# Moving the splitting of MLP weights out of attention 0 into four other stages, with two smaller shifts in attention

### What does this kernel compute?

```python
# layer 0: B=2, C=288, H=16 heads of 18, FF=1152, fp32
h = modulate(layernorm(x), shift_msa, scale_msa)
x = x + gate_msa * attention(h, W_qkv, b_qkv, W_proj, b_proj)
h = modulate(layernorm(x), shift_mlp, scale_mlp)
x = x + gate_mlp * (gelu(h @ W_fc1 + b_fc1) @ W_fc2 + b_fc2)
# layer 1: the same attention, then
gate_logits = xf @ w_gate                       # xf: modulated norm of x
topk_logits, topk_idx = top_k(gate_logits, 2)
gates = softmax(topk_logits)
hmid = gelu(einsum('tc,ech->eth', xf, w1) + b1)     # 4 experts
eo = einsum('eth,ehc->etc', hmid, w2) + b2
x = x + g_mlp * einsum('te,etc->tc', cw, eo)        # cw: the gates, 0 for unused experts
```

### Which lines change?

A class `Splitter` takes over the splitting of a piece. The six pieces of layer 0 are loaded raw in the projection stage and split by GpSimd directly into the tiles that the MLP reads, with no trip through device memory. The 24 pieces of layer 1 are dealt out: 3 to qkv of layer 0, 8 to attention 0, 10 to the MLP, 3 to qkv of layer 1. In attention, a span's sums are inverted and spread one step later, and the router's columns of layer 1 come one group later, the first group taking only the router's rows.

```diff
+class Splitter:
+    def load(self, pool):
...
+        if n:
+            pool.wait_ge(self.piece_split, n)
...
+            nc.gpsimd.dma_start(raw[:], M.w1[e, k * P:(k + 1) * P]).then_inc(self.raw_in, 16)
...
+    def split(self, pool):
...
+        pool.wait_ge(self.raw_in, 16 * self.raw_loads)
+        if n >= len(self.wparts):
+            pool.wait_ge(done, 16 * self.outs[slot])
+        nc.gpsimd.tensor_copy(w[0:r, 0, 0:width], raw[0:r, 0:width]).then_inc(self.hi_split, 1)
+        pool.wait_ge(self.hi_split, n + 1)
+        at, lo = (W_LO, 0) if strips else (slice(0, P), 1)
+        nc.gpsimd.tensor_tensor(w[at, lo, 0:width], raw[at, 0:width], w[at, 0, 0:width].bitcast(F32), ALU.subtract
+                                ).then_inc(self.piece_split, 1)
+        self.next = n + 1
+        if self.next < len(self.pieces):
+            self.load(pool)
+        pool.wait_ge(self.piece_split, n + 1)
...
+            nc.gpsimd.dma_start(T.w1_scr[idx, :, HI + k], w[:, 0, :].bitcast(F32)).then_inc(done, 16)
+            nc.gpsimd.dma_start(T.w1_scr[idx, :, LO + k], w[:, 1, :].bitcast(F32)).then_inc(done, 16)
...
 def qkv_stage
+        S = Splitter(nc, T, pieces, raw, [sb("w_parts", [P, 2, FF], F32R)], sem)
...
         def _(pool):
+            S.load(pool)
...
             pool.wait_ge(v_filled, 4)
+            for _ in range(len(pieces)):
+                S.split(pool)
             for c in range(QK_CHUNKS):
-                pool.wait_ge(stored[c], 16 * pieces[c] * (HALVES + 1))
+                pool.wait_ge(stored[c], 16 * stores[c] * (HALVES + 1))
             load_group(pool, T, 0, T.QS0, T.KS0, group_in)
+            S.finish(pool)
             pool.wait_ge(group_in, LOADS)
...
-TURN_LEAD, COPY_LAG, RECIP_LAG, SPREAD_LAG = 3, 1, 3, 6
+TURN_LEAD, COPY_LAG, RECIP_LAG, SPREAD_LAG = 3, 1, 4, 7
...
 def attention_stage
             def router_columns(n):
-                if n == 0:
-                    router_rows()
+                if n == TILES:
                     pool.wait_ge(wp_gated, B)
...
-            side = len(splits) if splits else TILES + B * GPB
-            per_group = -(-side // (GROUPS - SLOTS + 1))
+            LATER = GROUPS - SLOTS + 1
 
             def side_work(g):
-                for n in range((g - SLOTS + 1) * per_group, min((g - SLOTS + 2) * per_group, side)):
-                    if splits:
-                        split_piece(n)
-                    else:
-                        router_columns(n)
+                n = g - SLOTS + 1
+                if pieces:
+                    for half in range(HALVES):
+                        if half:
+                            pool.wait_ge(scores_ready, (n * HALVES + half) * KT * HG)
+                        for _ in range(n * HALVES + half, len(pieces), LATER * HALVES):
+                            S.split(pool)
+                    return
+                if n == 0:
+                    router_rows()
+                last = (TILES + B * GPB) if g == GROUPS - 1 else n * GPB
+                for m in range((n - 1) * GPB if n else 0, last):
+                    router_columns(m)
...
 def project_stage
         def _(sp):
-            sp.dma_start(T.w1[:, 0:STK, :].bitcast(F32), T.w1_scr[E, :, 0:STK, :]).then_inc(weights_in, 16)
-            sp.dma_start(T.w1[0:STACK, STK, :].bitcast(F32), T.w1_scr[E, 0:STACK, STK, :]).then_inc(weights_in, 16)
-            sp.dma_start(T.w2[:].bitcast(F32), T.w2_scr[E]).then_inc(weights_in, 16)
+            for n, (kind, k) in enumerate(own_pieces):
+                if n >= 2:
+                    sp.wait_ge(piece_split, n - 1)
+                w = raw[n % 2]
...
+                    sp.dma_start(w[:], W.w1[0, k * P:(k + 1) * P]).then_inc(raw_in[n % 2], 16)
...
+        @block.gpsimd
+        def _(pool):
...
+                nc.gpsimd.tensor_copy(hi, src).then_inc(hi_split, 1)
+                pool.wait_ge(hi_split, n + 1)
+                nc.gpsimd.tensor_tensor(lo, rest, high.bitcast(F32), ALU.subtract).then_inc(piece_split, 1)
+            pool.wait_ge(piece_split, len(own_pieces))
...
 def mlp_stage
+            S.load(pool)
+            for n in range(len(pieces)):
+                if n:
+                    pool.wait_ge(h_ready, n * NBLK * NF // len(pieces))
+                S.split(pool)
+            S.finish(pool)
...
-        splits = [(layers[0], E, 0, kind, k) for kind in (1, 2) for k in range(KC)]
-        splits += [(layers[1], e, e, kind, k) for e in range(E) for kind in (1, 2) for k in range(KC)]
+        splits = [(layers[1], e, e, kind, k) for e in range(E) for kind in (1, 2) for k in range(KC)]
...
-                qkv_stage(nc, T, l, W)
-                attention_stage(nc, T, l, W, splits if l == 0 else [])
+                qkv_stage(nc, T, l, W, splits[21:24] if l else splits[0:3])
+                attention_stage(nc, T, l, W, [] if l else splits[3:11])
...
-                mlp_stage(nc, T, l, W, layers[1])
+                mlp_stage(nc, T, l, W, splits[11:21], layers[1])
```

More of the change, by code:

```diff
@@ L458, in load_group, with __init__, finish @@
             eng.dma_start(K[rows, :, :].bitcast(F32), heads[1, k, i]).then_inc(sem, 16)
+class Splitter:
+    def __init__(self, nc, T, pieces, raw, wparts, sem):
+        self.nc, self.T, self.pieces, self.raw, self.wparts = nc, T, pieces, raw, wparts
+        self.raw_in = sem("raw_in")
+        self.hi_split = sem("hi_split")
+        self.piece_split = sem("piece_split")
+        self.piece_out = [sem(f"piece_out{n}") for n in range(len(wparts))]
+        self.raw_loads, self.outs, self.next = 0, [0] * len(wparts), 0
+    def load(self, pool):
+        nc, raw, n = self.nc, self.raw, self.next
+        M, idx, e, kind, k = self.pieces[n]
+        if n:
+            pool.wait_ge(self.piece_split, n)
+        if kind == 2:
+            src = M.w2[e].rearrange("(f p) n -> p f n", p=P)[:, KC * k:KC * (k + 1), :]
+            nc.gpsimd.dma_start(raw[:, 0:KC * C].rearrange("p (f n) -> p f n", f=KC), src).then_inc(self.raw_in, 16)
+        elif k < FULL:
+            nc.gpsimd.dma_start(raw[:], M.w1[e, k * P:(k + 1) * P]).then_inc(self.raw_in, 16)
+        else:
+            for m in range(len(PARTS)):
+                nc.gpsimd.dma_start(raw[m * REST:(m + 1) * REST], M.w1[e, FULL * P:C]).then_inc(self.raw_in, 16)
+        self.raw_loads += len(PARTS) if kind == 1 and k == FULL else 1
+    def split(self, pool):
+        nc, T, raw, n = self.nc, self.T, self.raw, self.next
+        M, idx, e, kind, k = self.pieces[n]
+        slot = n % len(self.wparts)
+        w, done = self.wparts[slot], self.piece_out[slot]
+        strips = kind == 1 and k == FULL
+        r, width = (STACK if strips else P), (FF if kind == 1 else KC * C)
+        pool.wait_ge(self.raw_in, 16 * self.raw_loads)
[10 more added lines that the diff above has]
+        pool.wait_ge(self.piece_split, n + 1)
+        if strips:
+            nc.gpsimd.dma_start(T.w1_scr[idx, 0:STACK, STK], w[0:STACK, 0, :].bitcast(F32)).then_inc(done, 16)
+        elif kind == 1:
+            nc.gpsimd.dma_start(T.w1_scr[idx, :, HI + k], w[:, 0, :].bitcast(F32)).then_inc(done, 16)
+            nc.gpsimd.dma_start(T.w1_scr[idx, :, LO + k], w[:, 1, :].bitcast(F32)).then_inc(done, 16)
+        else:
+            nc.gpsimd.dma_start(T.w2_scr[idx, :, :, KC * k:KC * (k + 1), :],
+                                w[:, :, 0:width].rearrange("p a (f n) -> p a f n", f=KC).bitcast(F32)
+                                ).then_inc(done, 16)
+        self.outs[slot] += 2 if kind == 1 and not strips else 1
+    def finish(self, pool):
+        assert self.next == len(self.pieces)
+        for slot, done in enumerate(self.piece_out):
+            if self.outs[slot]:
+                pool.wait_ge(done, 16 * self.outs[slot])
@@ L461, with qkv_stage @@
 QK_BANKS = 3
-def qkv_stage(nc, T, l, W):
+def qkv_stage(nc, T, l, W, pieces):
     with ExitStack() as ctx:
@@ L473, in qkv_stage @@
         parts = [sb(f"qk_parts{c}", [CHUNK_HEADS * D, 2, BLK], F32R) for c in range(QK_CHUNKS)]
+        raw = sb("w_f32", [P, FF], F32)
+        S = Splitter(nc, T, pieces, raw, [sb("w_parts", [P, 2, FF], F32R)], sem)
         psT = banks("xT", KC)
@@ L488, in qkv_stage @@
         stored = [sem(f"stored{c}") for c in range(QK_CHUNKS)]
-        pieces = [len(chunk_pieces(c)) for c in range(QK_CHUNKS)]
+        stores = [len(chunk_pieces(c)) for c in range(QK_CHUNKS)]
         def hT_of(i):
@@ L513, in _ @@
             for c in range(QK_CHUNKS):
-                sp.wait_ge(stored[c], 16 * pieces[c] * (NBLK + 1))
+                sp.wait_ge(stored[c], 16 * stores[c] * (NBLK + 1))
         @block.gpsimd
         def _(pool):
+            S.load(pool)
             v = T.V[:].rearrange("p g k (j d) -> p (g k j) d", j=HG)
@@ L533, in _ @@
             for c in range(QK_CHUNKS):
-                act.sem_inc(stored[c], 16 * pieces[c])
+                act.sem_inc(stored[c], 16 * stores[c])
             norm_root(nc, act, N, 0)
@@ L545, in body @@
```

(86 more changed lines are left out.)

### What did one profiled run look like?

The page is one execution under the profiler, slowest core; times in us unless marked ns, Lnnn a source line. Parts: engine busy times, 40 slices in busy tenths (PEclk is TensorE's granted clock), DMA queues, the critical chain, the costliest instruction groups (busy, mean ns, idle before and its releaser), DMA issues. The chain is left out here.

```text
span 1623.9 us, 25041 instructions
## 1 busy us (share of the span) xinstructions
PE 1400.8 (86%) x8657; PEld 870.6 (54%) x8657; DVE 1092.9 (67%) x1859; ACT 798.2 (49%) x1537; POOL 647.2 (40%) x873
## 2 busy tenths in 40 slices
PE   4787988998899879987789899999977299999995
PEld 2563333333333458976633333333325299999995
DVE  3657878887797254446489889889926556656663
ACT  0441766766677552225327677677763233333331
POOL 0125767767720000001269999995004612112121
PEclk9995989998899989998859999999998599999998
DMA  7275577657720309003660222220019466767673
GB/s 187 63 201 99 137 190 166 179 174 174 178 90 3 136 10 292 1 1 95 187 103 11 47 46 46 46 47 3 3 61 356 145 204 189 238 189 236 187 234 77
DMA packets 93396, 204.22 MB, mean 126 GB/s; under 512 B 35846, under 2 KB 61384, under 8 KB 90028
## 3 DMA queue, kind: packets, MB, share of 16 engines
q1 hardware_dynamic: 59788, 121.26, 23.4%
q0 software_dynamic: 33488, 81.41, 22.5%
HBM read 131.56 MB, written 72.12 MB: 125 GB/s over the span
## 5 line engine op out<-in xcount | busy, mean ns | idle before, releaser
L958 DVE TENSOR_REDUCE att_neg_max<-att_for_max 128x1 f32<-128x1024 f32 x512 | 601.7, 1220 | 106.5 <-PE att_for_max L1033 103.8
L943 ACT ACTIVATE att_probs<-att_scores 128x512 f32<-128x512 f32 x1002 | 523.9, 606 | 262.3 <-PE att_scores L1072 261.8
L1083 PE MATMUL att_out<-att_probs,V 128*32 128x512 f32 x2048 | 283.9, 627 | 3.9 <-ACT att_probs L943 2.0
L1072 PE MATMUL att_scores<-att_QS,att_KS 56*128 56x512 f32 x618 | 235.1, 467 | 38.1 <-DMA att_QS<-att_neg_max_rows 21.2
L1033 PE MATMUL att_for_max<-att_KS,att_QS 54*128 54x512 f32 x640 | 247.8, 474 | 0.7 <-DVE att_neg_max L958 0.5
L1072 PEld LDWEIGHTS att_scores<-att_QS,att_KS 56*128 56x128 f32 x618 | 105.4, 192 | 205.1 <-ACT att_probs L943 140.9
L1033 PE MATMUL att_for_max<-KS,QS 54*128 54x512 f32 x384 | 165.9, 535 | 25.8 <-DVE att_neg_max L958 13.1
L1875 ACT ACTIVATE experts_gelu<-experts_proj,experts_b 128x256 f32<-128x256 f32 x171 | 81.3, 475 | 208.6 <-PE experts_proj L1944 185.4
L1944 PE MATMUL experts_proj<-experts_x_parts,w_parts 128*128 128x256 f32 (+1 forms) x1197 | 174.1, 286 | 1.4 <-DVE experts_x_parts L1669 1.4
L1823 POOL DMA_INDIRECT sums_of_experts<-experts_y,experts_rows x38 | 61.3, 1613 | 260.0 <-DVE experts_y L1705 254.2
L1072 PE MATMUL att_scores<-QS,KS 56*128 56x512 f32 x384 | 150.7, 466 | 12.2 <-ACT att_probs L943 10.7
(11 more groups left out here) (227 smaller groups left out, 2004.9 us busy)
## 6 DMA issues: line engine op xcount, KB each, us to landing
w_parts<-w_parts SPq DMA_DIRECT2D x20, 2304.0 KB, 8.7
w_parts<-att_w_parts POOLq DMA_DIRECT2D x15, 864.0 KB, 5.9
w_parts<-w_parts SPq DMA_DIRECT2D x5, 2592.0 KB, 15.6
qk_halves<-qkv_qk_parts SPq DMA_DIRECT2D x40, 288.0 KB
w_parts<-att_w_parts POOLq DMA_DIRECT2D x20, 576.0 KB, 5.6
slot_rows<-mlp_blank_rows SPq DMA_DIRECT2D x2, 5145.0 KB, 28.2
att_QS<-qk_halves POOLq DMA_DIRECT2D x120, 72.0 KB
att_KS<-qk_halves POOLq DMA_DIRECT2D x60, 144.0 KB
```

The lines of the kernel that those rows point to most:

```text
L943: nc.scalar.activation(PR[st % 2][:, j, :], score_bank(st, n), ACT.Exp, scale=SCALE).then_inc(exp_done, 1)
L958: nc.vector.tensor_reduce(negm[half][:, c:c + 1], psM[ring % 2][:].rearrange("p a n -> p (a n)"), AX_X, ALU.max, negate=True).then_inc(rin ...
L1072: nc.tensor.matmul(score_bank(st, n), KS[g % SLOTS][rows, p, k * P:(k + 1) * P], QS[g % SLOTS][rows, half, p, :], start=True, stop=True).t ...
L1083: last = nc.tensor.matmul(psO[32 * j:32 * j + 32, :], T.V[:, g, k, 32 * j:32 * j + 32], PR[st % 2][:, j, :], start=(k == 0), stop=(k == KT ...
```

### How long did it take before?

| what | value |
|---|---|
| median of 3 runs | 1630.71 us (1628.98 to 1633.15) |
| the profiled execution's own time | 1625.62 us |
| span of the profiled execution | 1623.9 us |
| PE (TensorE) busy | 1400.8 us (86%) |
| DVE (VectorE) busy | 1092.9 us (67%) |
| ACT (ScalarE) busy | 798.2 us (49%) |
| POOL (GpSimd) busy | 647.2 us (40%) |
| DMA moved | 204.22 MB, mean 126 GB/s |

### What was expected?

Attention was taken as set by the loop of TensorE, VectorE and ScalarE around the scores, plus stalls. Sum: 1630.7 - 20 (attention 0) - 6 (attention 1) + 4 (qkv stages) = 1609 us, range 1596 to 1624.

### Did it help?

The kernel now needs 2.3% less time.

The changed kernel takes 1592.18 us (median; 1589.34 to 1594.51) against 1629.85 us before on the same chip: a ratio of 0.9771, 95% interval 0.9749 to 0.9792, some 37.7 us less. The prediction said 1609 us in 1596 to 1624. The profiled execution of before was, at 1625.62 us, quicker than its timed runs, the one of after the slowest of its runs (1594.51 us), so the two traces show 31.1 us of the gain.

| stage | before us | after us | difference | predicted |
|---|---|---|---|---|
| qkv, layer 0 | 82.6 | 90.4 | +7.8 | +2 |
| attention 0 | 417.0 | 379.9 | -37.1 | -20 |
| projection | 54.6 | 55.8 | +1.2 | 0 |
| MLP | 122.0 | 124.3 | +2.3 | 0 |
| qkv, layer 1 | 83.1 | 88.1 | +5.0 | +2 |

The account below looks back on a forecast made before the run.

Parts of the forecast that it names:

- two terms of the sum: Attention 0, 20 us of stalls saved; the two qkv stages, 2 us lost each, 4 in all.
- the forecast of 22: Whole kernel: 20 us saved in attention 0 and 6 in attention 1, less 4 lost in the qkv stages.
- 20 us predicted: Attention 0: with 8 of the 30 pieces left there, most of its 25.4 us excess over layer 1 should go.
- TensorE waits for a row maxima's DMA that comes late: Attention 0: the scores wait 13.8 us on TensorE for the maxima's DMA while split pieces keep the DMA busy.
- the floor: Attention: sixteen spans should cost the same in both layers, so layer 1's 336.8 us was set against layer 0's 362.2.
- the 25.4 us between the layers: Attention, first to last copy of the sums: layer 0's 362.2 us against layer 1's 336.8, the difference taken as stalls.
- the cause of the wait: Attention 0: the split pieces of the weights keep the DMA busy, so the scores wait 13.8 us for the maxima.
- the late loads of the groups: Attention 1: a group's loads, late behind router work, meet the maxima's store; earlier loads should save about 6 us.
- The later reading of the sums: Attention: removes waits that overlap with the 20 us counted for attention 0; given no size of its own.
- 6 us predicted: Attention 1: the slice at 920 loses 4.4 us to loads late behind router work; earlier loads save about 6.
- 4 us of loss predicted: Both qkv stages: three pieces each with one buffer; stores and first group's loads may slip, 2 us each.
- 0 predicted: Projection: layer 0's six pieces, some 20 us, 30 with loads, fit in over 50; MLP's ten lie beside full TensorE.

### Why was the prediction wrong?

It had the direction and where the gain would lie, but the time fell 4 us below its range, because two terms of the sum were mis-sized, in opposite directions: attention 0 gained more than was given, and the qkv stages lost more. The stages' differences add up to a gain of 31.1 us, 9.1 more than the forecast of 22; the other 6.6 of the 37.7 us measured lie between timed and traced executions and belong to no stage.

**Attention 0: 20 us predicted, 37.1 measured.** That TensorE waits for a row maxima's DMA that comes late held: its wait on the scores' main line fell from 13.8 to 0.5 us. Two steps failed. The first was the floor: the prediction took attention 1 as the cost without disturbance and gave back most of the 25.4 us between the layers. But attention 1 was disturbed too: the same prediction expected to save 6 us there. The floor stood in the trace of before: undisturbed spans took 22.0 us each, so thirteen intervals of that and the last two of 19.6 and 15.5 make 321 us, where layer 0 took 362.2 and layer 1 336.8 us; 321.9 was reached. The second was the cause of the wait: in attention 0 the prediction put it down to the pieces that keep the DMA busy, and left out of this term the late loads of the groups, which it priced for attention 1 alone.

**What made the gain.** The main cause is when a group's loads are issued. Before, GpSimd was still busy with pieces at the group boundary, five of them to a group, and the loads went out 8.4 to 10.5 us late in four of the five cases, across the store of the next maxima. Delaying only the loads by about 10 us in the changed kernel, with its 8 pieces kept, brought the wait back to 14.1 us, put 27.9 us back on attention 0 (379.9 to 407.8 us) and the kernel at 1618.14 us. The amount of splitting work counts too: with all 24 expert pieces in attention 0, and the loads on time, that stage took 396.3 us, 16.4 more. The later reading of the sums, which the prediction did not price apart, is worth 9.8 us: with it alone undone attention 0 took 389.7 us, and 5.0 of these are a small cast on VectorE, held behind GpSimd's subtractions. These three sum to 54.1 us, more than the gain, so they overlap. One overlap shows in the trace of before: TensorE waited 7.8 us for the inverted sums' DMA as well.

```profile
L1052 PE MATMUL att_for_max<-att_inverse_rows,sel_parts 128*128 128x512 f32 x14 | 7.6, 543 | 7.8 <-DMA att_inverse_rows<-att_inverse_parts 7.8
```

With the changed kernel's loads made late this wait was 2.4 us, with its sums read at the old step 0.7, with neither 0: the 7.8 us came with both together, and with more pieces.

The waits of 13.8 and 7.8 us are less than the gain, and the granted clock moved with them. Before, it fell to 0.50 (1.2 GHz) at 222.6 us, just after TensorE had waited 1.68 us for the inverted sums, and stayed there until 236.2, through the wait of 4.19 us for the maxima. TensorE's row at the fall, and then the stretch as a whole (span, PE, PEld, DVE, ACT, POOL, clock, DMA share, GB/s):

```profile
222.59 0.79 PE L1052 MATMUL att_for_max<-att_inverse_rows,sel_parts 128*128 128x512 f32 x1 [1.68 <-DMA att_inverse_rows<-att_inverse_parts]
```

```profile
222.60:236.20 13.60, 9.41 (x35) 3.50 (x37) 5.40 (x5) 4.15 (x8) 6.89 (x6) 0.50 0.83 159
```

From the first to the last copy of the sums it was 0.94 in the mean before and 1.00 (2.4 GHz) after. What part of the gain is the wait itself and what part the clock was not separated.

**Attention 1: 6 us predicted, 8.8 measured.** The reason held, loads of a group that are late behind the router's work: with the router's old order alone put back they ran into the store of the maxima again, and the stage took 397.5 instead of 382.7 us, the kernel 8.7 us more by the medians.

**The two qkv stages: 4 us of loss predicted, 12.8 measured, and for another reason.** The prediction had the stores and the first loads slip behind the pieces' DMA. They did come later, but so had TensorE's own work: in the first of these stages its last product ended 83.1 us after the first norm statistics, where it had ended after 74.5. With GpSimd's splitting cut to 8 columns and all its DMAs kept, the stages took 85.6 and 82.9 us, against 82.6 and 83.1 before the change: 2.8 us lost instead of 12.8. What held them was VectorE, behind GpSimd. In the first of the two stages the four scalar operations of line 344 took 8.7 us together where they had taken 3.2, and the three subtractions of line 430 5.5 where they had taken 3.2: 7.8 us more, as much as the stage lost. With the splitting cut they took 6.6 and 3.2, and the stage lost 3.0. In the timeline of the changed kernel such an operation ends when GpSimd's subtraction ends, at 84.6 us:

```profile
81.98 2.63 POOL L501 TENSOR_TENSOR qkv_w_parts<-qkv_w_f,qkv_w_parts 32x1152 fp32r<-32x1152 f32 x1
82.21 2.42 DVE L344 TENSOR_SCALAR qkv_var_eps<-qkv_mean_var 128x4 f32<-128x4 f32 x1
```

And at the start of the stage:

```profile
47.11 3.15 POOL L589 MEMSET V<- 128x3328 f32 x1
48.01 5.04 DVE L344 TENSOR_SCALAR qkv_var_eps<-qkv_mean_var 128x4 f32<-128x4 f32 x1
50.18 1.83 POOL L590 MEMSET KS<- 128x2048 f32 x1
51.93 1.09 POOL L591 MEMSET w_proj<- 128x1168 f32 x1
...
54.31 2.93 POOL L501 TENSOR_TENSOR qkv_w_parts<-qkv_w_f,qkv_w_parts 128x1152 fp32r<-128x1152 f32 x1
54.80 3.36 DVE L430 TENSOR_TENSOR qkv_wqkv_parts<-heads_out,qkv_wqkv_parts 128x864 fp32r<-128x864 f32 x1
```

The subtraction of line 430 takes 1.06 us when it runs alone, 3.36 beside GpSimd's. The 5.04 us of line 344 are not the splitting's: they lie beside memsets that the kernel before has too, where the same operation took 2.66 us; with the splitting cut it took 6.12, and that is about what the stage still lost. A piece's first load, which is issued ahead of the memsets, moves them to a later time.

The Trainium skill, "SBUF — State Buffer", section "Who interferes with whom", says that VectorE and GpSimd share a pair of ports, that casts, scalar operations and, beside a GpSimd instruction that reads SBUF, operations with two SBUF inputs of VectorE can lose it to GpSimd for a whole instruction, and that a reduction never contends. The traces agree on the reduction: the maxima's keep their mean of 1219 to 1220 ns before and after. They show more than one instruction for the scalar operation, which stood through parts of three memsets.

**Projection and MLP: 0 predicted, 1.2 and 2.3 us measured.** In the MLP VectorE's subtraction of the hidden parts slows beside GpSimd's ten pieces from 693 to 1134 ns in the mean; the stage, which TensorE fills, loses little. That this made the 2.3 us was not tried, and it is within the scatter: the same MLP took 121.7 us in the run that made only the loads late, against 122.0 before the change. Its row before, and then after:

```profile
L1317 DVE TENSOR_TENSOR mlp_hidden_parts<-heads_out,mlp_hidden_parts 128x512 fp32r<-128x512 f32 x36 | 24.9, 693 | 1.2
```

```profile
L1390 DVE TENSOR_TENSOR mlp_hidden_parts<-heads_out,mlp_hidden_parts 128x512 fp32r<-128x512 f32 x36 | 40.8, 1134 | 1.2
```

**What stays open.** With all 24 expert pieces left in attention 0 the kernel took 0.972 of the time before (0.9688 to 0.9752), against 0.9771 (0.9749 to 0.9792) with the pieces dealt out: the intervals just meet, so whether the dealing out gains or loses is not settled. It saves 16.4 us in attention 0 by the traces and costs 14.4 in the two qkv stages. That the loads keep time and that layer 0's pieces skip device memory is common to both.

### What carries over to other kernels?

Read the floor of a repeated stage from its undisturbed repetitions (22.0 us a span here), not from a sister stage that may be disturbed as well. Bulk loads that may go at any time should go right behind the event that frees their buffer, ahead of side work, so that they are over when a small, urgent store comes: here this was worth 27.9 us in one stage. Work moved to GpSimd beside VectorE is not free where VectorE's operations stand on the path: here the splitting of six pieces cost 10.0 us in two qkv stages, and that of ten, in an MLP that TensorE fills, 2.3 us, which is within the scatter.

### What did the runs show of the hardware?

A scalar operation of VectorE on 128x4, which takes 0.17 us alone, took 5.04 us beside GpSimd's memsets: it lasted through the rest of one and two more that followed without a gap, and ended at 53.05 us with the last at 53.02. A store of the maxima, four small DMAs, reached TensorE 12.7 us after its first issue when a group's 18 loads were being issued around it among 30 pieces. It took 8.0 us with such loads among 8 pieces, 8.9 us with such loads and no pieces, and 7.5 us among 24 pieces with no such loads near.
